# Placing GpSimd's per-group work in a linear-attention loop, and two buffers for the joined keys and values

## The chip, the cores and the metric

The kernel runs on one core of a Trainium2 chip. The metric is the device time of one execution in microseconds. TensorE (matmuls and transpositions), VectorE, ScalarE, GpSimd and SyncE (DMA) each follow a program of their own and wait for one another with semaphores.

## What is computed

The reference is a stack of four layers of cross-attention and feed-forward over 4096 tokens of width 128, each added to x through a tanh gate. Only the joint between the feed-forward of layer 2 and the attention of layer 3 matters here:

```python
# layer 2, feed-forward: two experts per token; their outputs are combined and normalised
out = jnp.einsum('bse,bsed->bsd', gate_probs, expert_out)
out = (out - mu) / jnp.sqrt(var + EPS) * ln_g + ln_b
x = x + jnp.tanh(g_ffn[2]) * out
# layer 3, attention, linear in the sequence; 8 heads of 64, a null key and value ahead of the others
q = layer_norm(_layernorm(x) @ Wq, ln_q_g, ln_q_b)
k, v = jnp.split(context @ Wkv, 2, axis=-1)
q = softmax(q, axis=-1) * 8.0            # over the head's width
k = softmax(k, axis=2)                   # over the keys
ctx = jnp.einsum('bhnd,bhne->bhde', k, v)
out = layer_norm(jnp.einsum('bhnd,bhde->bhne', q, ctx), ln_out_g, ln_out_b)
x = x + jnp.tanh(g_xattn[3]) * (out @ Wout)
```

The last feed-forward's router (top 2 of 8 experts) follows on this x.

## The kernel before

The 4096 tokens are 32 tiles of 128. `linear_programs` (from L2023) runs one software pipeline on all engines: `for i in range(FIRST, NT + 9)`, with FIRST = -17 and NT = 32. In iteration i each engine works off a fixed list of steps, each for a tile at its own distance from i, and a step does nothing when its tile doesn't exist. The order of the steps on an engine is written out by hand, and a wait holds up all that is behind it on the same engine. Four tiles make a group; `quad(t)` (L2096) gives the group of t when t is its last tile, and otherwise none, so a step called with `quad(i + 9)` runs in one of four iterations.

Three strands meet in the loop.

The first, class `Combine` (L1420 to L1552), finishes layer 2. SyncE loads both experts' rows (`load_rows`, 16 DMAs, after all of them are stored). ScalarE's `scale` (L1473) weighs the two rows of a tile's tokens, GpSimd's `total` (L1482) adds them for a group of four tiles (one operation on 512 columns), VectorE's `row_moments` and `row_mean` (L1489, L1495) take mean and variance of a tile, GpSimd's `root` (L1501, four short operations with waits between) makes scale and offset for a group, ScalarE's `normal` (L1514) applies them to a tile, and GpSimd's `update` (L1521, two operations on 512 columns) adds the group to x. Then VectorE takes the moments of x (`x_moments_of`, `x_mean_of`) and ScalarE an epsilon from them (`x_eps_of`).

The second is the attention. For keys: TensorE `keys`, VectorE `key_maximum` and `key_centred` (L2499 and L2502), ScalarE `key_exponents`, TensorE `values`, `turn_keys` and `keys_values`. VectorE's `combined` (L2519) joins the result with GpSimd's `null_values` (L2166) into `cmb`, `key_denominators` (L2528) makes the reciprocals `rk`, and GpSimd's `key_norm` (L2149) multiplies the two into a ring `cms`. There is one `cmb` and one `rk`, so `combined` of tile t waits until `key_norm` of tile t - 1 is done. For queries: `turn_x`, `queries`, VectorE `query_offset` and `query_maximum`, GpSimd `query_centred` (L2158), ScalarE `query_exponents` (which makes `pq`), TensorE `turn_queries` and `outputs`, and the steps behind it to `residual`, which adds to x. `qc`, which `query_centred` writes, is single: the next one waits until ScalarE has read it.

The third is the router of the last feed-forward: VectorE's `choose` at i = 3 modulo 4, GpSimd's `prefix` and `roots_on_pool` at i = 0 modulo 4, and two indirect DMAs of GpSimd per tile from i = 9 on (`scatter_tile`).

GpSimd's list for iteration i (L2186 to L2197) is:

```python
            query_centred(i + 2)
            key_norm(key_tile(i) - 2)
            router.prefix(pool, quad(i - 5))
            router.scatter_tile(pool, i - 9)
            roots(i)
            before.update(pool, quad(i + 9))
            shifted(i + 3)
            null_values(key_tile(i))
            router.roots_on_pool(pool, quad(i - 1))
            before.root(pool, quad(i + 13))
            before.total(pool, quad(i + 17))
```

`key_tile(i)` is i + 3. By these distances `update`, `root` and `total` all run at i = 2 modulo 4. `row_moments` and `row_mean` take tile i + 13 on VectorE, `normal` tile i + 9 and `scale` tile i + 17 on ScalarE. `normal` stands there between `query_exponents` and `turned_outputs`; `scale` stands behind `x_eps_of`.

Of the kernel before, what the change touches and what calls it, by code (L numbers as in the profile page):

```python
# [10 lines left out]
ALU = mybir.AluOpType  # L11
# [3 lines left out]
P = 128  # L15
# [95 lines left out]
def reused(eng, sem, value):  # L111

    if not isinstance(value, int) or value > 0:
        eng.wait_ge(sem, value)
# [1908 lines left out]
def linear_programs(nc, core, ph, before, gate, wq_dram, wkv_dram, null_kv, lnq_g, lnq_b, lno_g, lno_b, wout_dram, r, wr_dram, cap, route_gate):  # L2023

    HD = 64
    H = 8
    I = H * HD
    J = I // P
# [2 lines left out]
    LEAD = KEY_LEAD  # L2031
    EARLY = KEY_EARLY
    RING = LEAD + 2
    FIRST = -17
    wq = ph.sb("wq", [P, I])
    wqm = ph.sb("wqm", [P, 2])
    wqc = ph.sb("wqc", [P, I])
# [29 lines left out]
    kS = ph.sb("kS", [P, I])  # L2067
    v = ph.sb("v", [P, H, E1])
    nvt = ph.sb("nvt", [P, 2, J, E1])
    cmb = ph.sb("cmb", [P, 2, J, E1])  # L2070
    rk = ph.sb("rk", [P, 2, J])
    cms = ph.sb("cms", [P, RING, 2, J, E1])
    qT = ph.sb("qT", [P, J, 2, S])
    rq = ph.sb("rq", [P, 2, J])
# [21 lines left out]
    def quad(t):  # L2096

        return t // 4 if t % 4 == 3 else -1
# [30 lines left out]
    def gpsimd(pool):  # L2129
        pool.memset(half[:, :], -0.5).then_inc(s["filled"], 1)  # L2130
        pool.memset(ones[:, :], 1.0).then_inc(s["filled"], 1)
        pool.memset(v[:, :, HD:E1], 1.0).then_inc(s["filled"], 1)
        pool.wait_ge(s["w_in"], 16 * W_DMAS)
        pool.wait_ge(s["filled"], 3)
        pool.wait_ge(s["nv_scaled"], 2)
        pool.wait_ge(s["shift_ready"], 1)

        def roots(t):

            if not -AHEAD <= t < NT:  # L2140
                return
            if is_tile(t + AHEAD):
                pool.wait_ge(s["ve_ready"], t + AHEAD + 1)
            if is_tile(t):
                pool.wait_ge(s["vo_ready"], t + 1)
            own = slice(0 if is_tile(t + AHEAD) else 1, 2 if is_tile(t) else 1)
            pool.tensor_tensor(root[:, t + AHEAD, own], var[:, t + AHEAD, own], half[:, own], ALU.pow).then_inc(s["roots_ready"], 1)

        def key_norm(t):  # L2149

            if not is_tile(t):
                return
            pool.wait_ge(s["rk_ready"], t + 1)
            reused(pool, s["o_ps"], t - RING + 1)
            pool.tensor_tensor(cms[:, t % RING, :, :, :], cmb[:, :, :, :], rk[:, :, :].unsqueeze(3).broadcast_to([P, 2, J, E1]), ALU.mult
                               ).then_inc(s["cms_ready"], 1)

        def query_centred(t):  # L2158
            if not is_tile(t):
                return  # L2160
            pool.wait_ge(s["mq_ready"], t + 1)
            reused(pool, s["pq_ready"], t)
            pool.tensor_tensor(qc[:, :, :], qb[:, t % 2, :, :], nmq[:, :].unsqueeze(2).broadcast_to([P, H, HD]), ALU.add
                               ).then_inc(s["qc_ready"], 1)

        def null_values(t):  # L2166
            if not is_tile(t):
                return
            pool.wait_ge(s["ek_ready"], 2 * t + 2)
            reused(pool, s["cmb_ready"], t)  # L2170
            en = ek[:, I:I + H].rearrange("p (j b) -> p b j", b=2)
            pool.tensor_tensor(nvt[:, :, :, :], en.unsqueeze(3).broadcast_to([P, 2, J, E1]),
                               nv[:, :].unsqueeze(1).unsqueeze(1).broadcast_to([P, 2, J, E1]), ALU.mult).then_inc(s["nvt_ready"], 1)

        def shifted(t):
            if not is_tile(t):
                return
            pool.wait_ge(s["xnT_ps"], t + 1)
            pool.wait_ge(s["qsq_ready"], t + 1)
            pool.wait_ge(before.s["xbn_ready"], t + 1)  # L2180
            pool.tensor_tensor(core.x[:, t, :], core.x[:, t, :], shift[:, :], ALU.add).then_inc(s["x_shifted"], 1)

        for k in range(EARLY):
            key_norm(k - 2)
            null_values(k)
        for i in range(FIRST, NT + 9):  # L2186
# [6 lines that stand above are left out]
            shifted(i + 3)  # L2193
            null_values(key_tile(i))
            router.roots_on_pool(pool, quad(i - 1))
            before.root(pool, quad(i + 13))
            before.total(pool, quad(i + 17))  # L2197
        router.scattered(pool)

    def tensor(pe):  # L2200
# [172 lines left out]
    def scalar(act):  # L2373
# [67 lines left out]
        for i in range(FIRST, NT + 9):  # L2441
            k = key_tile(i)
            turned_keys(k - 1)
            query_exponents(i + 1)
            before.normal(act, i + 9)
            turned_outputs(i - 1)
            key_exponents(k)
            turned_queries(i + 1)
            values(k)
            turned_x(i + 5)  # L2450
            output_variance(i)
            before.x_eps_of(act, i + 5)
            before.scale(act, i + 17)
            router.turned(act, quad(i - 3), ps_t)
            router.normalise(act, quad(i - 2))
        router.exponents(act, 1.0)

    def vector(dve):
# [60 lines left out]
        def combined(t):  # L2519
            if not is_tile(t):  # L2520
                return
            dve.wait_ge(s["cm_ps"], t + 1)
            dve.wait_ge(s["nvt_ready"], t + 1)
            reused(dve, s["cms_ready"], t)
            V.tensor_tensor(cmb[:, :, :, :].rearrange("p b j e -> p b (j e)"), ps_cm[:, :, 0:J * E1],
                            nvt[:, :, :, :].rearrange("p b j e -> p b (j e)"), ALU.add).then_inc(s["cmb_ready"], 1)

        def key_denominators(t):  # L2528
            if not is_tile(t):
                return  # L2530
            dve.wait_ge(s["cmb_ready"], t + 1)
            V.reciprocal(rk[:, :, :], cmb[:, :, :, HD]).then_inc(s["rk_ready"], 1)

        def query_offset(t):
            if not is_tile(t):
# [60 lines left out]
        for i in range(FIRST, NT + 9):  # L2596
            k = key_tile(i)
            query_maximum(i + 2)
            query_denominators(i)
            outputs(i)  # L2600
            query_squares(i + 4)
            query_variance(i + 4)
            key_maximum(k)
            output_moments(i)
            key_centred(k)
            output_mean(i)
            query_offset(i + 3)
            combined(k - 1)
            before.row_moments(dve, i + 13)
            residual(i - 1)  # L2610
            before.x_moments_of(dve, i + 5)
            before.row_mean(dve, i + 13)
            router.read(dve, quad(i - 4), ps_l)
            router.slots(dve, quad(i - 5), ps_l)
            key_denominators(k - 1)
            before.x_mean_of(dve, i + 5)
            summed(i - 1)
            router.choose(dve, quad(i - 4))
            router.aggregate(dve, i - 1, s["summed"])
            router.offsets(dve, quad(i - 2))  # L2620
# [143 lines left out]
```

## Time and profile before

| | |
|---|---|
| three runs | 1686.43, 1688.52, 1692.43 us; median 1688.52 |
| profiled execution | 1691.86 us, span 1690.1 us |
| busy share of the span | TensorE 73%, VectorE 57%, ScalarE 43%, GpSimd 50% |
| granted TensorE clock, mean | 0.866 of full |

The span is the time from the first to the last instruction of the profiled execution; the time beside it includes what lies around. In the page's letters PE is TensorE (PEld its weight loads), DVE is VectorE, ACT is ScalarE and POOL is GpSimd. Shares over the whole span mix stages with different limits, so the rows below are all from the loop just described and the stretch ahead of it. A row of a timeline ends with the idle time of its engine just before it and the engine, tile and line that ended this idle time, where there was any to speak of.

### The profile page before, as it was taken

To read this page: it belongs to the slowest core of one execution; us is meant where nothing else is said; L and a number is where in the kernel's file an instruction comes from. 1 tells how busy PE (TensorE), PEld (TensorE's weight loads), DVE (VectorE), ACT (ScalarE), POOL (GpSimd) and SP (SyncE) were. 2 spreads that over 40 slices of the span, in tenths; PEclk is the share of its full clock that TensorE was granted. 3 is DMA by queue.
4 is the path that set the end of the run, shared out by engine and by line. 5 is a ranking of instruction groups with operands and counts; after the bars stand their busy time and mean duration, and the time that the engine had idled before them with its cause. 6 is when DMAs were issued, how large, how long until landed. Compare 5 with 4: busy or idle time off the path is not lost. (4 is left out here: it accounts for less than half of the span.)

```text
span 1690.1 us, 36142 instructions
## 1 busy us (share of the span) xinstructions
PE 1236.2 (73%) x11766; PEld 995.4 (59%) x11766; DVE 957.3 (57%) x2772; ACT 727.6 (43%) x1774; POOL 853.2 (50%) x1123
## 2 busy tenths in 40 slices
PE   3888872936888597554189894878888844999991
PEld 2666662934666475443178774556666633888881
DVE  3877761246999676465422223777778831444444
ACT  2765640314888354442033334555545521222222
POOL 1446564425777134555434444667777762333334
PEclk9998885976999899775589997999899966999996
DMA  5322202634333002011267764000000002222215
GB/s 132 109 87 87 73 15 77 195 90 117 112 102 89 13 1 59 10 38 41 89 191 196 198 194 114 2 2 9 14 18 15 18 28 77 57 78 65 75 36 154
DMA packets 156239, 130.06 MB, mean 77 GB/s; under 512 B 21531, under 2 KB 133933, under 8 KB 156081
## 3 DMA queue, kind: packets, MB, share of 16 engines
q1 hardware_dynamic: 142672, 105.23, 22.2%
q0 software_dynamic: 11264, 21.07, 3.7%
q8 instruction: 88, 1.44, 0.4%
q10 hardware_dynamic: 2144, 1.75, 0.3%
q14 instruction: 71, 0.57, 0.1%
HBM read 89.77 MB, written 40.57 MB: 77 GB/s over the span
## 5 line engine op out<-in xcount | busy, mean ns | idle before, releaser
L1342 POOL DMA_INDIRECT l_rows_out<-l3e_y,l3e_target x80 | 77.7, 971 | 177.1 <-DVE l3e_y L1330 164.9
L1298 ACT ACTIVATE l3e_sT<-l3e_ps_h 128x256 f32<-128x256 f32 x160 | 61.3, 383 | 178.6 <-PE l3e_ps_h L1269 149.8
L1342 POOL DMA_INDIRECT l_rows_out<-l2e_y,l2e_target x80 | 77.8, 972 | 111.1 <-DVE l2e_y L1328 95.0
L1316 DVE TENSOR_TENSOR l3e_hT<-l3e_sT,l3e_ps_h 128x256 f32<-128x256 f32 x160 | 67.4, 421 | 98.9 <-ACT l3e_sT L1298 97.0
L1295 ACT ACTIVATE l2e_hT<-l2e_ps_h,l2e_b 128x256 f32<-128x256 f32 x160 | 66.6, 473 | 110.2 <-PE l2e_ps_h L1264 105.1
L1268 PE MATMUL l3e_ps_h<-l3e_xT,l3e_w 128*128 128x256 f32 x320 | 100.8, 397 | 4.9 <-DVE l3e_xT L1307 0.6
L1269 PE MATMUL l3e_ps_h<-l3e_xT,l3e_w 128*128 128x256 f32 x320 | 96.1, 382 | 0.0
L1066 POOL DMA_INDIRECT l_rows_in<-l2a_rt_rows,l2f_slot x64 | 62.8, 982 | 65.3 <-DVE l2f_slot L1056 47.1
L1278 PE MATMUL l2e_ps_y<-l2e_w,l2e_hT 128*128 128x128 f32 x640 | 80.0, 278 | 0.5 <-issue 0.4
L1264 PE MATMUL l2e_ps_h<-l2e_xT,l2e_w 128*128 128x256 f32 x320 | 78.0, 388 | 0.7 <-DVE l2e_xT L1307 0.6
L1278 PE MATMUL l3e_ps_y<-l3e_w,l3e_hT 128*128 128x128 f32 x640 | 78.0, 275 | 0.0
L1278 PEld LDWEIGHTS l2e_ps_y<-l2e_w,l2e_hT 128*128 128x128 f32 x640 | 75.8, 194 | 1.1 <-issue 0.8
L347 POOL TENSOR_TENSOR l1a_side<-l1a_side,l1a_neg 128x1024 f32<-128x1024 f32 x32 | 75.8, 2370 | 0.0
L1278 PEld LDWEIGHTS l3e_ps_y<-l3e_w,l3e_hT 128*128 128x128 f32 x640 | 74.7, 192 | 0.1
L1066 POOL DMA_INDIRECT l_rows_in<-l3a_rt_rows,l3f_slot x64 | 64.6, 1009 | 19.2 <-issue 18.6
L338 POOL TENSOR_TENSOR l0a_kbd<-l0a_kT,l0a_own 128x512 f32<-128x512 f32 x32 | 34.4, 1074 | 77.1 <-ACT l0a_kT L503 76.8
L1268 PEld LDWEIGHTS l3e_ps_h<-l3e_xT,l3e_w 128*128 128x128 f32 x320 | 53.5, 192 | 27.2 <-DVE l3e_hT L1316 20.0
L1269 PEld LDWEIGHTS l3e_ps_h<-l3e_xT,l3e_w 128*128 128x128 f32 x320 | 61.5, 192 | 8.6
L1264 PEld LDWEIGHTS l2e_ps_h<-l2e_xT,l2e_w 128*128 128x128 f32 x320 | 59.4, 196 | 8.0 <-issue 1.0
L428 PE MATMUL l0a_ps_t<-ident,l0a_p 128*128 128x128 f32 x256 | 43.8, 299 | 21.9 <-DVE l0a_rt_spot L1043 11.9
L338 POOL TENSOR_TENSOR l1a_kbd<-l1a_kT,l1a_own 128x512 f32<-128x512 f32 x32 | 34.2, 1070 | 47.5 <-ACT l1a_kT L503 47.5
L1307 DVE COPY l2e_xT<-l2e_ps_x 128x256 f32<-128x256 f32 x40 | 17.0, 425 | 68.5 <-PE l2e_ps_x L1254 31.5
(524 smaller groups left out, 3760.0 us busy)
## 6 DMA issues: line engine op xcount, KB each, us to landing
l2e_w<-in_L_ffn_w SPq DMA_DIRECT2D x80, 256.0 KB
l1a_side<-in_fside_Bx16xSxS SPq DMA_DIRECT2D x32, 512.0 KB, 3.7
l0e_w<-in_L_ffn_w SPq DMA_DIRECT2D x32, 256.0 KB
l_rows_in<-l0a_fill_rows SPq DMA_DIRECT2D x14, 528.0 KB, 2.7
l_rows_out<-l0a_fill_rows SPq DMA_DIRECT2D x12, 512.0 KB
l3e_w<-in_L_ffn_W SPq DMA_DIRECT2D x24, 256.0 KB
l2e_rows<-l_rows_in SPq DMA_DIRECT2D x40, 132.0 KB
l3e_rows<-l_rows_in SPq DMA_DIRECT2D x40, 132.0 KB
```

Source lines behind the costliest of these rows:

```text
L338: pool.tensor_tensor(kbd[:, t % 2, :, :, :], kT[:, :, :].unsqueeze(2).broadcast_to([P, 2, HG, S]), own[:, :].unsqueeze(1).unsqueeze(3).bro ...
L347: pool.tensor_tensor(buf, buf, neg[:, t, :].unsqueeze(1).broadcast_to([P, H16, S]), ALU.add).then_inc(s["side_ready"], 1)
L428: last = nc.tensor.transpose(ps_t[:, j, :], p[:, 2 * j:2 * j + 2, :].rearrange("q a k -> q (a k)"), core.ident[:, :])
L1066: pool.indirect_dma_start(out=r.rows_in, out_offset=bass.IndirectOffsetOnAxis(ap=r.slot[:, k, t:t + 1], axis=0), in_=self.rows[:, t, k, :] ...
L1264: nc.tensor.matmul(ps_h[f][:, 0:CHUNK], w1[:, k, f * P:(f + 1) * P], xT[:, b, :], start=True, stop=True).then_inc(h_ps, 1)
L1268: nc.tensor.matmul(ps_h[f % 2][:, 0:CHUNK], w1[:, k, f * P:(f + 1) * P], xT[:, b, :], start=True, stop=True)
L1269: nc.tensor.matmul(ps_h[2 + f % 2][:, 0:CHUNK], w3[:, k, f * P:(f + 1) * P], xT[:, b, :], start=True, stop=True).then_inc(h_ps, 1)
L1278: last = nc.tensor.matmul(ps_y[a][:, 0:D], hT[:, b, f, a * P:(a + 1) * P], w2[:, k, f, :], start=(f == 0), stop=(f == FC - 1))
L1295: nc.scalar.activation(hT[:, b, f, :], ps_h[f][:, 0:CHUNK], act_func, **bias).then_inc(h_ready, 1)
L1298: nc.scalar.activation(sT[:, f % 2, :], ps_h[f % 2][:, 0:CHUNK], act_func).then_inc(s_ready, 1)
L1316: nc.vector.tensor_tensor(hT[:, b, f, :], sT[:, f % 2, :], ps_h[2 + f % 2][:, 0:CHUNK], ALU.mult).then_inc(h_ready, 1)
L1342: pool.indirect_dma_start(out=r.rows_out, out_offset=bass.IndirectOffsetOnAxis(ap=target[:, c % 2, a:a + 1], axis=0), in_=y[:, c % 2, a, : ...
```

## The change

The steps of `Combine` get other distances: `root` goes from i + 13 to i + 14, `total` and `scale` from i + 17 to i + 20, `row_moments` and `row_mean` from i + 13 to i + 14; `update` and `normal` stay at i + 9. With this `update` runs at i = 2 modulo 4, `total` at i = 3 modulo 4 and `root` at i = 1 modulo 4, each in an iteration of its own. The loop begins three iterations earlier, at -20, for the first scales. `cmb` and `rk` get a second buffer, used by even and odd tiles in turn, and `combined` waits for the `key_norm` of the tile before the last one.

```diff
--- before.py
+++ after.py
@@ -2031,7 +2031,7 @@
     LEAD = KEY_LEAD
     EARLY = KEY_EARLY
     RING = LEAD + 2
-    FIRST = -17
+    FIRST = -20
     wq = ph.sb("wq", [P, I])
     wqm = ph.sb("wqm", [P, 2])
     wqc = ph.sb("wqc", [P, I])
@@ -2067,8 +2067,8 @@
     kS = ph.sb("kS", [P, I])
     v = ph.sb("v", [P, H, E1])
     nvt = ph.sb("nvt", [P, 2, J, E1])
-    cmb = ph.sb("cmb", [P, 2, J, E1])
-    rk = ph.sb("rk", [P, 2, J])
+    cmb = ph.sb("cmb", [P, 2, 2, J, E1])
+    rk = ph.sb("rk", [P, 2, 2, J])
     cms = ph.sb("cms", [P, RING, 2, J, E1])
     qT = ph.sb("qT", [P, J, 2, S])
     rq = ph.sb("rq", [P, 2, J])
@@ -2152,7 +2152,7 @@
                 return
             pool.wait_ge(s["rk_ready"], t + 1)
             reused(pool, s["o_ps"], t - RING + 1)
-            pool.tensor_tensor(cms[:, t % RING, :, :, :], cmb[:, :, :, :], rk[:, :, :].unsqueeze(3).broadcast_to([P, 2, J, E1]), ALU.mult
+            pool.tensor_tensor(cms[:, t % RING, :, :, :], cmb[:, t % 2, :, :, :], rk[:, t % 2, :, :].unsqueeze(3).broadcast_to([P, 2, J, E1]), ALU.mult
                                ).then_inc(s["cms_ready"], 1)
 
         def query_centred(t):
@@ -2193,8 +2193,8 @@
             shifted(i + 3)
             null_values(key_tile(i))
             router.roots_on_pool(pool, quad(i - 1))
-            before.root(pool, quad(i + 13))
-            before.total(pool, quad(i + 17))
+            before.root(pool, quad(i + 14))
+            before.total(pool, quad(i + 20))
         router.scattered(pool)
 
     def tensor(pe):
@@ -2450,7 +2450,7 @@
             turned_x(i + 5)
             output_variance(i)
             before.x_eps_of(act, i + 5)
-            before.scale(act, i + 17)
+            before.scale(act, i + 20)
             router.turned(act, quad(i - 3), ps_t)
             router.normalise(act, quad(i - 2))
         router.exponents(act, 1.0)
@@ -2521,15 +2521,15 @@
                 return
             dve.wait_ge(s["cm_ps"], t + 1)
             dve.wait_ge(s["nvt_ready"], t + 1)
-            reused(dve, s["cms_ready"], t)
-            V.tensor_tensor(cmb[:, :, :, :].rearrange("p b j e -> p b (j e)"), ps_cm[:, :, 0:J * E1],
+            reused(dve, s["cms_ready"], t - 1)
+            V.tensor_tensor(cmb[:, t % 2, :, :, :].rearrange("p b j e -> p b (j e)"), ps_cm[:, :, 0:J * E1],
                             nvt[:, :, :, :].rearrange("p b j e -> p b (j e)"), ALU.add).then_inc(s["cmb_ready"], 1)
 
         def key_denominators(t):
             if not is_tile(t):
                 return
             dve.wait_ge(s["cmb_ready"], t + 1)
-            V.reciprocal(rk[:, :, :], cmb[:, :, :, HD]).then_inc(s["rk_ready"], 1)
+            V.reciprocal(rk[:, t % 2, :, :], cmb[:, t % 2, :, :, HD]).then_inc(s["rk_ready"], 1)
 
         def query_offset(t):
             if not is_tile(t):
@@ -2606,10 +2606,10 @@
             output_mean(i)
             query_offset(i + 3)
             combined(k - 1)
-            before.row_moments(dve, i + 13)
+            before.row_moments(dve, i + 14)
             residual(i - 1)
             before.x_moments_of(dve, i + 5)
-            before.row_mean(dve, i + 13)
+            before.row_mean(dve, i + 14)
             router.read(dve, quad(i - 4), ps_l)
             router.slots(dve, quad(i - 5), ps_l)
             key_denominators(k - 1)
```

## Rows read from the trace of the kernel before

**Rows 1.** Windows: stretch, length, busy us of PE, PEld, DVE, ACT, POOL; PEclk, DMA.

```profile
1092.90:1129.06 36.16, 29.50 (x401) 22.30 (x400) 29.00 (x89) 21.88 (x57) 23.52 (x31) 0.95 0.01 2
1129.06:1167.91 38.85, 31.62 (x416) 23.84 (x415) 31.30 (x104) 22.50 (x58) 26.30 (x35) 0.96 0.02 5
1167.91:1209.95 42.04, 34.68 (x415) 26.04 (x415) 31.84 (x104) 22.39 (x58) 32.51 (x41) 0.88 0.05 15
...
1249.86:1291.37 41.51, 34.63 (x416) 26.08 (x416) 31.80 (x98) 20.06 (x50) 31.29 (x41) 0.88 0.05 15
```

**Rows 2.** Windows of single iterations, i = 14 to 17, 22 to 25.

```profile
1209.95:1222.38 12.43, 8.06 (x137) 6.20 (x137) 8.81 (x24) 6.50 (x17) 11.62 (x15) 0.94 0.04 12
1222.38:1232.35 9.97, 9.86 (x87) 7.95 (x91) 5.99 (x24) 3.70 (x11) 6.28 (x9) 0.73 0.05 15
1232.35:1242.16 9.81, 8.01 (x135) 6.09 (x129) 9.46 (x33) 5.03 (x13) 8.28 (x14) 1.00 0.06 17
1242.16:1249.86 7.70, 6.66 (x71) 4.76 (x71) 7.34 (x23) 5.65 (x14) 6.30 (x9) 1.00 0.05 18
1291.37:1300.67 9.30, 8.98 (x146) 7.21 (x145) 8.22 (x21) 5.30 (x13) 8.73 (x9) 1.00 0.05 16
1300.67:1309.58 8.91, 7.36 (x103) 5.48 (x102) 7.83 (x26) 4.24 (x10) 6.29 (x9) 1.00 0.06 18
1309.58:1320.59 11.01, 8.60 (x99) 6.19 (x99) 9.30 (x31) 4.04 (x10) 8.24 (x14) 0.85 0.04 13
1320.59:1328.09 7.50, 6.75 (x78) 4.75 (x70) 6.96 (x21) 5.53 (x14) 6.30 (x8) 1.00 0.07 21
```

**Rows 3.** Timeline, GpSimd: start, us, engine, line, operation, tiles, [idle before].

```profile
1218.23 1.07 POOL L2172 TENSOR_TENSOR l3a_nvt<-l3a_ek,l3a_nv 128x520 f32<-128x520 f32 x1
1219.27 0.23 POOL L1507 TENSOR_SCALAR l2c_veps<-l2c_moments 128x4 f32<-128x4 f32 x1
...
1221.16 1.26 POOL L1487 TENSOR_TENSOR l2c_got<-l2c_got 128x512 f32<-128x512 f32 x1
1222.38 1.04 POOL L2163 TENSOR_TENSOR l3a_qc<-l3a_qb,l3a_nmq 128x512 f32<-128x512 f32 x1
```

**Rows 4.** Timeline, ScalarE and VectorE, at the start of i = 15.

```profile
1221.24 0.49 ACT L1518 ACTIVATE l2c_got<-l2c_got,l2c_nmr,l2c_rstd 128x128 f32<-128x128 f32 x1 [3.91 <-POOL l2c_nmr L1512]
...
1224.56 0.70 DVE L2525 TENSOR_TENSOR l3a_cmb<-l3a_ps_cm,l3a_nvt 128x520 f32<-128x520 f32 x1 [3.79 <-POOL l3a_cms L2155]
```

**Rows 5.** List of waits, 1078.5 to 1343.5: us in total, times, longest.

```profile
DVE l3a_cmb L2525 <- POOL l3a_cms L2155: 21.1, 9, 3.9
ACT l2c_got L1518 <- POOL l2c_nmr L1512: 19.6, 5, 4.1
```

**Rows 6.** Timeline, GpSimd's query_centred opening i = 2, 6, 10, 18, 24.

```profile
1092.90 1.04 POOL L2163 TENSOR_TENSOR l3a_qc<-l3a_qb,l3a_nmq 128x512 f32<-128x512 f32 x1 [0.64 <-ACT l3a_pq L2419]
...
1129.06 1.04 POOL L2163 TENSOR_TENSOR l3a_qc<-l3a_qb,l3a_nmq 128x512 f32<-128x512 f32 x1 [1.81 <-ACT l3a_pq L2419]
...
1167.91 1.05 POOL L2163 TENSOR_TENSOR l3a_qc<-l3a_qb,l3a_nmq 128x512 f32<-128x512 f32 x1 [1.28 <-ACT l3a_pq L2419]
...
1249.86 1.04 POOL L2163 TENSOR_TENSOR l3a_qc<-l3a_qb,l3a_nmq 128x512 f32<-128x512 f32 x1 [0.91 <-ACT l3a_pq L2419]
...
1309.58 1.04 POOL L2163 TENSOR_TENSOR l3a_qc<-l3a_qb,l3a_nmq 128x512 f32<-128x512 f32 x1 [2.14 <-DVE l3a_nmq L2548]
```

**Rows 7.** VectorE, L2499: timeline, and its group (busy, mean ns).

```profile
1209.63 0.21 DVE L2499 TENSOR_SCALAR l3a_nmk<-l3a_nmk,l3a_nnk 128x8 f32<-128x8 f32 x1
...
1218.32 1.01 DVE L2499 TENSOR_SCALAR l3a_nmk<-l3a_nmk,l3a_nnk 128x8 f32<-128x8 f32 x1
...
L2499 DVE TENSOR_SCALAR l3a_nmk<-l3a_nmk,l3a_nnk 128x8 f32<-128x8 f32 x28 | 19.5, 698 | 0.0
```

**Rows 8.** Timeline, lead-in: GpSimd's update 0, ScalarE's normal of tile 4.

```profile
1044.59 1.26 POOL L1529 TENSOR_TENSOR l2c_got<-l2c_got,l2c_lnp 128x512 f32<-128x512 f32 x1 [2.38 <-ACT l2c_got L1518]
...
1049.26 0.49 ACT L1518 ACTIVATE l2c_got<-l2c_got,l2c_nmr,l2c_rstd 128x128 f32<-128x128 f32 x1 [4.25 <-POOL l2c_nmr L1512]
```

## The prediction

> **What bounds the kernel now.** I first split the span into its stages and found the stage that the change touches, the attention of the last layer, from about 1025 to 1402 us. It is a loop over 32 tiles that all engines walk in the same order; I count its iterations by i, and call the start of an iteration the start of `query_centred` (L2163) on GpSimd. I took the stretches of four iterations from i = 2 on as windows [rows 1]: 36.16 us for i = 2 to 5, 38.85 for 6 to 9, 42.04 for 10 to 13 and 41.51 for 18 to 21. Then I took single iterations [rows 2]: those of i = 14 to 17 (12.43, 9.97, 9.81, 7.70, together 39.91) and of i = 22 to 25 (9.30, 8.91, 11.01, 7.50, together 36.72). The second set is a control that the kernel holds in itself: from i = 19 on there is no root and no total left to do, while update, scatter, choice and prefix go on.
>
> The long iteration is the one with i = 2 modulo 4, since update, root and total of a group of four tiles all fall into it. GpSimd is busy for 11.62 of its 12.43 us [rows 2]. The order of its last steps [rows 3] says who waits: null values at 1218.23, the root from 1219.27 to 1221.16, the total to 1222.38, and only then the next `query_centred`. Others stand still for this [rows 4]: ScalarE's first `normal` of the next group idles 3.91 us for the root's last product, with the copy that TensorE needs queued behind it (TensorE is busy for only 8.06 of the 12.43 us [rows 2]); VectorE's `combined` idles 3.79 us until `key_norm` has read the single `cmb`. The list of waits shows the pattern [rows 5]: ScalarE waited 19.6 us in 5 such places between i = 0 and i = 27, VectorE 21.1 us in 9. These waits lie beside one another, so they are one delay, not several. What follows is slow too: after its pause TensorE's granted clock is 0.73 of full in i = 15, between the levels 1.2 and 2.4 GHz, and 1.00 in the control's i = 23 [rows 2].
>
> **The change, part by part.** Times are for the profiled execution, span 1690.1 us, 1691.86 us with what lies around it. That is 3.34 above the median of the three runs, 1688.52; I work out a saving and take it from both.
>
> Taken out of i = 2 modulo 4: root and total, 1219.27 to 1222.38, 3.11 us [rows 3]. The update stays. With GpSimd busy nearly throughout, 12.43 - 3.11 = 9.32; the control has 9.30 for such an iteration [rows 2]. I take 9.3 from i = 10 on, and 3.11 less for i = 2 and 6.
>
> Put in at i = 1 modulo 4: the root, 1.89 us (four short instructions and their gaps, 1219.27 to 1221.16 [rows 3]). GpSimd's cover there is its wait for `pq` at the end of the iteration: 1.28 us at i = 9, 0.91 at i = 17, 1.81 at i = 5, before the scatter has begun [rows 6]. What sticks out is 0.6, 1.0 and 0.1 us. So i = 13 (8.1 now, by the same wait as i = 9) becomes 8.7, and i = 17, 7.70 now, becomes 8.7. Without any cover it would be 1.89 each. Its inputs, the row means of tile i + 14, come from VectorE in the same iteration ahead of `key_denominators`, and its result is wanted two iterations later, so the 3.91 us wait goes altogether. Late next is GpSimd itself.
>
> Put in at i = 3 modulo 4: the total, 1.22 us (1221.16 to 1222.38 [rows 3]). At i = 23 GpSimd waits 2.14 us for VectorE at the end [rows 6], which hides it whole, so from below it costs nothing: 8.91 us. From above it holds VectorE up for its own length: 8.91 + 1.22 = 10.13. I take 9.6 for i = 11, because at i = 15 to 23 VectorE is the one waited for and the total reads the same memory, and 8.9 for i = 15 and 19, for in the new order the last total falls at i = 11. The total waits for ScalarE's `scale` of tile i + 20 in the same iteration, queued behind `x_eps_of`; behind that wait stand the next `query_centred` and with it TensorE's queries. In the trace the scale follows `output_variance` by about the length of GpSimd's root, shift and null values, so I price that wait at nothing, with the 1.22 as its upper bound too.
>
> The rule in the way: VectorE's `key_centred` step on 128x8 values (L2499) lasts 0.21 us where GpSimd is idle and 1.01 us where it begins beside GpSimd's null values [rows 3, 7]. Its mean over 28 is 0.70, so most of them are held up. The router's choice is made of such steps. The Trainium skill, page "SBUF — State Buffer", section "Who interferes with whom", says that a VectorE operation with two inputs in SBUF, or in a two-port mode, and a GpSimd operation share a port pair which the first to start holds to its end. By that rule the trace agrees, and it speaks against putting the total beside the choice: the sum by it takes the upper value, 10.13 instead of 9.6 at i = 11 and 1.22 instead of 0.6 at i = 7, 1.1 us less gain in all; by the trace's cover alone (8.91, and nothing at i = 7) it would be 1.3 more.
>
> The two buffers of `cmb` and `rk`: `combined` of a tile no longer waits for `key_norm` of the tile before. Of the 21.1 us [rows 5] most coincides with the root's delay and is counted there. What is left is VectorE's lead in the iterations where GpSimd is late; I give it 0.5 us from i = 22 on, between 0 and 1. The wider tiles add no instruction.
>
> Three more iterations at the front contain scales only, which ScalarE does while nothing else is ready. In the lead-in ScalarE waits 4.25 us for the second root [rows 8] with the copy of the first turned tile behind it. In the new order that root is made in time, but it and a total stand ahead of update 0 on GpSimd: 3.11 us, of which the 2.38 that GpSimd idles there now [rows 8] cover most, and the total waits about 0.5 for a scale. So the update comes 3.11 - 2.38 + 0.5 = 1.2 us later, the bound on one side; on the other I allow 1.5 us of the 4.25. I take 0.7 earlier, nearer to the gain, since the longest wait of the lead-in disappears. Iterations -2 to 1 lose 3.11 at i = -2, most of it beside other waits, and gain a root at i = 1, where only 0.64 us [rows 6] cover it: 1.3 more at worst, 1.5 less at best. I take 1.0 less, because the idle time of later iterations [rows 6] takes up such an excess.
>
> i = 0 modulo 4 (prefix and router roots) is not touched: 9.81 at i = 16 and 11.01 at i = 24, where TensorE's clock is 1.00 and 0.85 [rows 2]. I take the middle, 10.5, and 11.0 for i = 20; both ends are kept.
>
> The sum, each against [rows 1, 2]:
> - lead-in and i = -2 to 1: 0.7 + 1.0 = 1.7
> - i = 2 to 5: 3.11 less, 0.1 more for the root; the total beyond the 0.64 of cover [rows 6] 0.6 more, the lag after the stall 0.3 less: 2.7
> - i = 6 to 9: 3.11 less, 0.6 more for the root, 0.6 for the total: 1.9
> - i = 10 to 13: 9.3 + 9.6 + 10.5 + 8.7 = 38.1 against 42.04: 3.9
> - i = 14 to 17: 9.3 + 8.9 + 10.5 + 8.7 = 37.4 against 39.91: 2.5
> - i = 18 to 21: 9.3 + 8.9 + 11.0 + 7.5 = 36.7 against 41.51: 4.8
> - from i = 22: 0.5
>
> Together 18.0 us: 1691.86 - 18.0 = 1673.9 for a profiled execution, 1688.52 - 18.0 = 1670.5 for the median. With every lower value (9.81 for i = 0 modulo 4, 8.91 for all i = 3 modulo 4, the better lead-in) about 24.7 are saved, 1663.8; with every upper one (10.1, 11.0, 9.6, the worse lead-in) about 6.7, 1681.8. That is the forecast's own range.
>
> **The rivals.**
> 1. The moved work comes back in full. GpSimd is the bound, and five roots (i = 1 to 17) and four totals (i = -1 to 11) cost their whole 5 x 1.89 + 4 x 1.22 = 14.3 us, where the sum above holds some 5.5 of it: 8.8 less gain, 1679.3, and up to 1684 if the lead-in also goes the wrong way. For it: GpSimd idles only 0.57 of the 9.30 us of i = 22 [rows 2]. Against it: the 1.28 and 2.14 us waits [rows 6] are real cover.
> 2. The chain through TensorE, ScalarE and VectorE sets these iterations, and the root was merely the last to end. Then only the few tenths between GpSimd and the others come back: about 1.5 us saved, 1687. For it: VectorE is busy for 9.46 of 9.81 us in i = 16. Against it: i = 22 and 23 run in 18.21 where i = 14 and 15 take 22.40, with the same choice, update and scatter [rows 2].
> 3. The other side: freed from waiting for `key_norm`, VectorE runs into GpSimd more often. L2499 has a mean of 0.70 us over 28 executions [rows 7]; if every one took 1.01, 28 x 0.31 = 8.7 us more; choice held by a total twice, 2.4; and the longer chain leaves TensorE waiting so that the clock stays down, 9.97 instead of 8.91 in five places, 5.3. On top of rival 1 that is 1679.3 + 16.4 = 1696. It decides from about 9 us of such holding on, and only if the cover is gone too. For it: [rows 7]. Against it: VectorE only moves ahead where GpSimd is busy anyway.
> 4. More gain than forecast: the clock stays up through i = 0 modulo 4 and the choice fits into the time that `combined` gives back: 1660.
>
> **How the numbers follow.** Chances: forecast 0.63, rival 1 0.15, rival 2 0.08, rival 3 0.06, rival 4 0.08. About 0.3%, 5 us, is what a measurement of this kernel can tell from no change, so faster means under 1683.5: the forecast, rival 4 and most of rival 1, 0.84; within: rival 2, the end of rival 1 and half of the milder forms of rival 3, 0.11; slower 0.05. The range 1662 to 1684 leaves out rivals 2 and 3, a little of 1, and most of 4: 0.2.
>
> **What would show it.** In the changed profile the ScalarE wait for the root's product in the loop must be gone; the iterations with i = 2 modulo 4 should last about 9.3 us and end with null values, GpSimd without idle time; those with i = 1 modulo 4 about 8.7 with the root in them; i = 15 and 19 about 9 at a clock near 1.00. If i = 3 modulo 4 lasts 10 us or more with VectorE steps of over a microsecond beside the total, it is the port. If the stretch from i = 10 to 21 is not at least 6 us shorter, GpSimd was not what the others waited for, and the prediction is wrong.

## The result, and the profile after

The changed kernel takes 1661.01 us in the median (nine runs, 1649.32 to 1665.77), against 1686.26 for the kernel before (ten runs beside it): a ratio of 0.9841, 95% interval 0.9817 to 0.9864, 27 us by the ratio. Its profiled execution takes 1661.39 us, span 1659.7, which is 30.4 less than the span before. The forecast was 1670.5, the range 1662 to 1684: the time lies 1 us below the range. What follows finds out where the 9 to 11 us more came from.

Part of the 30.4 has nothing to do with the change: the last matmuls of the experts ahead of this attention begin 1.50 us earlier (1022.31 before, 1020.81 after), and in other executions up to 12 us earlier. So I measure **the stage**, from these matmuls to the `query_centred` that opens i = 29. Timelines of the kernel before, and then of the changed kernel:

```profile
1022.31 1.95 PE L1278 MATMUL l2e_ps_y<-l2e_w,l2e_hT 128*128 128x128 f32 x16
...
1354.15 1.04 POOL L2163 TENSOR_TENSOR l3a_qc<-l3a_qb,l3a_nmq 128x512 f32<-128x512 f32 x1
```

```profile
1020.81 1.95 PE L1278 MATMUL l2e_ps_y<-l2e_w,l2e_hT 128*128 128x128 f32 x16
...
1323.87 1.04 POOL L2163 TENSOR_TENSOR l3a_qc<-l3a_qb,l3a_nmq 128x512 f32<-128x512 f32 x1
```

331.84 and 303.06 us: 28.78 less. The windows of four iterations (as in [rows 1]: i = 2 to 5, 6 to 9, 10 to 13, 18 to 21), in the changed kernel:

```profile
1091.12:1121.16 30.04, 27.45 (x366) 20.09 (x365) 28.13 (x86) 21.11 (x55) 23.42 (x32) 1.00 0.01 2
1121.16:1158.35 37.19, 32.44 (x445) 24.20 (x444) 32.72 (x105) 22.80 (x59) 26.29 (x36) 0.95 0.02 6
1158.35:1195.42 37.07, 31.89 (x421) 23.75 (x414) 32.29 (x105) 21.45 (x54) 32.38 (x42) 0.95 0.05 16
1229.92:1263.27 33.35, 29.42 (x383) 22.20 (x383) 29.26 (x94) 19.45 (x48) 29.59 (x38) 1.00 0.06 18
```

Single iterations (as in [rows 2]): i = 11 and 12, i = 14 to 17, i = 23 and 24. The granted clock, third number from the end, is 1.00 in all but i = 12:

```profile
1167.66:1175.61 7.95, 6.94 (x101) 5.14 (x100) 7.50 (x32) 4.53 (x13) 7.46 (x9) 1.00 0.06 19
1175.61:1186.78 11.17, 8.55 (x101) 6.05 (x99) 9.27 (x26) 4.39 (x11) 8.26 (x15) 0.85 0.04 14
1195.42:1204.76 9.34, 9.16 (x120) 7.50 (x121) 7.26 (x24) 5.48 (x13) 8.79 (x11) 1.00 0.05 16
1204.76:1211.48 6.72, 5.49 (x68) 3.80 (x70) 6.22 (x30) 3.31 (x10) 6.23 (x9) 1.00 0.07 23
1211.48:1221.27 9.79, 8.06 (x135) 6.14 (x131) 9.22 (x28) 5.08 (x13) 8.26 (x14) 1.00 0.05 17
1221.27:1229.92 8.65, 7.44 (x100) 5.42 (x101) 8.29 (x26) 6.36 (x15) 7.94 (x13) 1.00 0.05 18
1272.58:1280.37 7.79, 7.33 (x103) 5.48 (x102) 7.38 (x26) 4.12 (x10) 6.28 (x9) 1.00 0.07 21
1280.37:1290.05 9.68, 7.37 (x102) 5.34 (x99) 9.22 (x31) 4.23 (x10) 8.23 (x14) 1.00 0.05 17
```

In the timelines, i = 14 ends with null values and the root stands at the end of i = 17 (GpSimd, compare [rows 3]); `normal` and `combined`, which idled 3.91 and 3.79 us in [rows 4], start with no idle time before them:

```profile
1201.75 0.48 ACT L1518 ACTIVATE l2c_got<-l2c_got,l2c_nmr,l2c_rstd 128x128 f32<-128x128 f32 x1
...
1203.73 1.07 POOL L2172 TENSOR_TENSOR l3a_nvt<-l3a_ek,l3a_nv 128x520 f32<-128x520 f32 x1
1204.76 1.04 POOL L2163 TENSOR_TENSOR l3a_qc<-l3a_qb,l3a_nmq 128x512 f32<-128x512 f32 x1
...
1204.89 0.70 DVE L2525 TENSOR_TENSOR l3a_cmb<-l3a_ps_cm,l3a_nvt 128x520 f32<-128x520 f32 x1
...
1228.03 0.23 POOL L1507 TENSOR_SCALAR l2c_veps<-l2c_moments 128x4 f32<-128x4 f32 x1
...
1229.76 0.20 POOL L1512 TENSOR_TENSOR l2c_nmr<-l2c_gap,l2c_rstd 128x4 f32<-128x4 f32 x1
```

Of the two groups of [rows 5], VectorE's wait for `key_norm` is gone from the list of waits, and ScalarE's wait for the root is 2.2 us in two places of the lead-in. GpSimd's waits of [rows 6] at the openings of i = 6, 10 and 18 are gone too, and the 2.14 us at i = 24 are 1.03.

### The profile page after: what moved, and what is told of

Its sections match the earlier page's. It is cut to its first block and busy times, and to the rows that moved or that the text cites. A ratio compares the mean times of both kernels' runs of the same rounds, so it can differ in the third digit from the quotient of the medians.

```text
span 1659.7 us, 36142 instructions
## 1 busy us (share of the span) xinstructions
PE 1224.2 (74%) x11766; PEld 985.2 (59%) x11766; DVE 957.3 (58%) x2772; ACT 727.9 (44%) x1774; POOL 854.2 (51%) x1123
## 3 DMA queue, kind: packets, MB, share of 16 engines
q8 instruction: 88, 1.44, 0.4%
```

## The experiments

The ratios are to runs of the kernel before beside each; the stage is that of the profiled execution, with its starts and ends read as above.

| kernel | median, us | ratio, 95% interval | stage, us |
|---|---|---|---|
| before | 1686.26 | 1 | 331.84 |
| changed | 1661.01 | 0.9841 [0.9817, 0.9864] | 303.06 |
| changed, again | 1657.44 | 0.9850 [0.9825, 0.9874] | 303.22 |
| spread alone | 1675.99 | 0.9902 [0.9866, 0.9937] | 318.61 |
| buffers alone | 1685.36 | 0.9975 [0.9951, 0.9999] | 331.79 |
| root left at i = 2 modulo 4 | 1688.13 | 0.9986 [0.9967, 1.0005] | 328.38 |
| root there, a group earlier | 1660.07 | 0.9860 [0.9828, 0.9892] | 311.46 |
| total at i = 0 modulo 4 | 1658.37 | 0.9816 [0.9784, 0.9848] | 303.21 |
| total on VectorE | 1652.77 | 0.9823 [0.9796, 0.9849] | 297.30 |
| that, and most of the root | 1655.54 | 0.9840 [0.9811, 0.9869] | 303.42 |
| prefix ahead of key norm | 1653.47 | 0.9781 [0.9757, 0.9805] | 296.68 |
| that, and total on VectorE | 1655.87 | 0.9799 [0.9768, 0.9831] | 298.55 |

**The spread alone** (the changed kernel with these lines as before):

```diff
-    cmb = ph.sb("cmb", [P, 2, 2, J, E1])
-    rk = ph.sb("rk", [P, 2, 2, J])
+    cmb = ph.sb("cmb", [P, 2, J, E1])
+    rk = ph.sb("rk", [P, 2, J])
...
-            reused(dve, s["cms_ready"], t - 1)
+            reused(dve, s["cms_ready"], t)
```

> The changed kernel, but with one buffer of the joined keys and values and of their reciprocals, as before. Theory A (the gain beyond the forecast comes from the second buffer, which lets VectorE run the choice ahead): the iterations with i = 3 modulo 4 last about 8.9 us at i = 15 and 19, as i = 23 of the kernel before, instead of 6.72 and 6.71; those with i = 0 modulo 4 last 10.5 to 11.0 instead of 9.8; VectorE's wait for key_norm is back in the list of waits; time about 1670 us. Rival B (the spread alone does it, since the clock stays up once the stall is gone): i = 15 and 19 last about 6.7, i = 16 about 9.8, time about 1661 us.

Theory A holds. The windows of i = 15 and 16:

```profile
1213.85:1222.76 8.91, 6.66 (x97) 4.74 (x95) 6.42 (x25) 4.01 (x11) 6.31 (x8) 1.00 0.05 17
1222.76:1233.81 11.05, 8.62 (x99) 6.19 (x99) 9.50 (x33) 4.30 (x11) 8.28 (x13) 0.85 0.05 15
```

8.91 is the length of the control's i = 23 before [rows 2], to the hundredth. For i = 16 the theory's length came too, but the runs below show that these iterations change their clock in the same kernel, so it speaks for nothing by itself. The timeline of i = 15 (VectorE and GpSimd) says what is in it:

```profile
1216.05 0.70 DVE L2525 TENSOR_TENSOR l3a_cmb<-l3a_ps_cm,l3a_nvt 128x520 f32<-128x520 f32 x1 [2.11 <-POOL l3a_cms L2155]
...
1218.41 0.76 POOL L2147 TENSOR_TENSOR l3a_root<-l3a_var,l3a_half 128x2 f32<-128x2 f32 x1
1218.99 1.68 DVE L996 SCALAR_TENSOR_TENSOR l3a_rt_lg<-l3a_rt_picks,l3a_rt_lg 128x32 f32<-128x32 f32 x1
1219.12 0.47 POOL L2181 TENSOR_TENSOR x<-x,l3a_shift 128x128 f32<-128x128 f32 x1
1219.54 1.08 POOL L2172 TENSOR_TENSOR l3a_nvt<-l3a_ek,l3a_nv 128x520 f32<-128x520 f32 x1
...
1222.76 1.04 POOL L2163 TENSOR_TENSOR l3a_qc<-l3a_qb,l3a_nmq 128x512 f32<-128x512 f32 x1 [2.14 <-DVE l3a_nmq L2548]
```

`combined` waits 2.11 us for `key_norm`, and so the choice starts that much later; by then GpSimd has left the scatter for its root, shift and null values, and one step of the choice (L996) takes 1.68 us and ends as the null values do. `query_centred` then waits 2.14 us for VectorE. In the changed kernel the choice lies beside the scatter and L996 takes 0.19 us:

```profile
1207.75 0.19 DVE L996 SCALAR_TENSOR_TENSOR l3a_rt_lg<-l3a_rt_picks,l3a_rt_lg 128x32 f32<-128x32 f32 x1
```

So the second buffer removes 2.11 us of waiting and 1.49 of being held, of which GpSimd's idle 2.14 us show in the iteration.

**The buffers alone** (the kernel before with two of `cmb` and `rk`):

```diff
-    cmb = ph.sb("cmb", [P, 2, J, E1])
-    rk = ph.sb("rk", [P, 2, J])
+    cmb = ph.sb("cmb", [P, 2, 2, J, E1])
+    rk = ph.sb("rk", [P, 2, 2, J])
...
-            reused(dve, s["cms_ready"], t)
+            reused(dve, s["cms_ready"], t - 1)
```

> The kernel before with two buffers of the joined keys and values and of their reciprocals, root and total where they were. Theory A (the second buffer is worth much by itself): i = 23 falls from 8.91 to about 7.8 and i = 24 from 11.01 to about 9.7, the iterations with i = 2 modulo 4 stay at 12.4 with ScalarE's wait of some 3.9 us for the root, i = 15 falls from 9.97 to 8 or 8.5; together 6 to 10 us, time 1676 to 1680 us. Rival B (the buffer is worth about the 0.5 us of the forecast, up to 1): i = 23 and 24 as in the kernel before, time 1685 to 1686 us.

Neither theory holds whole: the time is B's, i = 23 falls to 7.78 as A says, but i = 15 does not fall: 10.70 us, 0.73 more than before. The window of i = 15 and TensorE's timeline at its start:

```profile
1223.72:1234.42 10.70, 10.70 (x78) 8.39 (x78) 5.77 (x28) 3.52 (x10) 6.30 (x8) 0.63 0.05 14
```

```profile
1223.69 1.09 PE L2295 MATMUL l3a_ps_t<-ident,l3a_pq 128*128 128x128 f32 x4 [4.20 <-ACT l3a_oT L2405]
...
1226.14 2.05 PE L2334 MATMUL l3a_ps_ym<-l3a_w_out,l3a_oT 128*128 128x128 f32 x8
```

With the root where it was, TensorE stands 4.20 us for the copy behind `normal`, comes back at the lower of its two levels (L2334 takes 2.05 us; 1.06 or 1.14 at full clock), and is then the busy engine, 10.70 of 10.70 us. VectorE's lead is worth nothing there. What i = 12 and 20 gain (9.82 and 9.83 against 11.43 and 11.47), i = 7, 11, 15 and 19 give back (44.47 against 40.22). The stage is unchanged; by the runs it is 4 us less, with an interval from 0 to 8.

**The root left where it was**, total, scale and buffers as changed:

```diff
-            before.root(pool, quad(i + 14))
+            before.root(pool, quad(i + 13))
...
-            before.row_moments(dve, i + 14)
+            before.row_moments(dve, i + 13)
...
-            before.row_mean(dve, i + 14)
+            before.row_mean(dve, i + 13)
```

> The changed kernel, but with the root and its row moments and means an iteration later, at i = 2 modulo 4 as before; total, scale and the two buffers as changed. Theory A (the root in the long iteration makes ScalarE and TensorE stand): i = 2 modulo 4 lasts 9.3 + 1.9 = 11.2 us, i = 1 modulo 4 about 7.7 instead of 8.65, ScalarE waits 2 to 3 us for the root's last product at i = 3 modulo 4, and the clock falls behind it; seven groups by about 1 us, and up to 1 us more in each for the clock: 1668 to 1675 us. Rival B (GpSimd is the bound everywhere and nothing covers the root): what i = 2 modulo 4 gains i = 1 modulo 4 loses, time about 1661 us.

Theory A in kind, and far more in size: nearly the whole gain is gone. The windows of i = 14 and 15, and ScalarE's timeline:

```profile
1208.80:1220.00 11.20, 7.97 (x136) 6.17 (x135) 10.28 (x27) 4.72 (x12) 10.39 (x13) 1.00 0.05 14
1220.00:1231.32 11.32, 10.05 (x78) 7.84 (x78) 5.57 (x29) 4.66 (x12) 6.29 (x9) 0.70 0.04 13
```

```profile
1220.08 0.49 ACT L1518 ACTIVATE l2c_got<-l2c_got,l2c_nmr,l2c_rstd 128x128 f32<-128x128 f32 x1 [3.96 <-POOL l2c_nmr L1512]
```

The total's 1.23 us leave i = 14 (12.43 to 11.20), and i = 15 takes them back, since ScalarE still waits 3.96 us. Moving the root is worth 25 us of the stage, total and buffers without it 3.5.

**The root there, but a group earlier**, with FIRST at -24 and row moments and means at i + 17:

```diff
-            before.root(pool, quad(i + 14))
-            before.total(pool, quad(i + 20))
+            before.root(pool, quad(i + 17))
+            before.total(pool, quad(i + 24))
...
-            before.scale(act, i + 20)
+            before.scale(act, i + 24)
```

> The changed kernel with the root back in the iterations with i = 2 modulo 4, but one group of four tiles earlier (its moments at i + 17), so that its result is wanted five iterations later and not in the next one; total and scale go four iterations further ahead, at i + 24. Theory A (what the root costs at i = 2 modulo 4 is ScalarE's wait for its result, with the copy for TensorE behind it, and TensorE's low clock after that pause): i = 2 modulo 4 lasts 11.2 us up to i = 14, i = 1 modulo 4 7.7 to 8.1, i = 3 modulo 4 stays at 6.7 to 8.0 with a clock of 1.00, no wait of ScalarE for the root's product; against the changed kernel about 9 us more in the former and 4.7 less in the latter and in the total of i = 11: 1664 to 1668 us. Rival B (the long iteration on GpSimd by itself makes TensorE stand): i = 3 modulo 4 lasts 10.6 to 11.4 at a clock of 0.70, as with the root late, and the time is 1680 to 1688 us.

Theory A. The windows of i = 14 and 15:

```profile
1190.76:1201.98 11.22, 10.87 (x158) 8.79 (x158) 10.31 (x27) 6.66 (x17) 10.41 (x14) 1.00 0.04 14
1201.98:1208.72 6.74, 4.61 (x70) 3.23 (x72) 6.28 (x27) 2.84 (x9) 6.25 (x8) 1.00 0.07 23
```

The same four steps at the same place give the same 11.2 us, but nobody waits for them, TensorE is busy for 10.87 of them, and i = 15 takes 6.74. From i = 6 to 17 this kernel needs 108.86 us and the changed one 108.76. So it is not the length of GpSimd's iteration that costs, but that ScalarE wanted its last result at once. Its stage is 8 us longer in other places (i = 2 to 5 alone 5.8); the runs don't separate the two kernels.

**The total at i = 0 modulo 4:**

```diff
-            before.total(pool, quad(i + 20))
+            before.total(pool, quad(i + 19))
```

> The changed kernel with the total an iteration later, at i = 0 modulo 4 (one before the other), beside the router's roots and not beside the choice. In the changed kernel i = 11 and 12 last 7.95 + 11.17 = 19.12 us with a total in i = 11, i = 15 and 16 last 6.72 + 9.79 = 16.51 without: 2.6 us for an operation of about 1.2. Theory A (the total counts by GpSimd's time alone, and the slow iteration behind it has another cause): i = 11 falls to 6.7, i = 12 rises to 11.2 or 12.4, time 1660 to 1662 us. Rival B (beside the choice the total holds VectorE up and costs twice): i = 11 and 12 together about 17.7, four or five such places, time about 1655 us.

For the pair it was about the time is rival B's, i = 11 and 12 take 17.74 us instead of 19.12, but not for its reason. The total costs about its own length in either place: i = 11 is 1.23 us shorter without it, and i = 12, with it, takes 11.02 at full clock, against 9.81 with the total on VectorE (below):

```profile
1171.78:1182.80 11.02, 9.25 (x146) 7.19 (x145) 10.42 (x32) 5.54 (x14) 9.49 (x15) 1.00 0.05 15
```

What the pair gains is the clock at i = 12, which is 0.85 in the changed kernel. There TensorE's pause for the router's prefix sums is 2.54 us long, here 1.32. But i = 4 takes 9.20 instead of 7.72, and i = 16, which does not differ from that of the changed kernel, 11.46 instead of 9.79: over all, the same stage.

**The changed kernel again:**

> The changed kernel itself, beside the others on the same chip. Its iterations with i = 0 modulo 4 came in two lengths at the same code, 9.8 us at a clock of 1.00 and 11.0 to 11.5 at 0.85. If the level is fixed by the order of the work, i = 16, 20 and 24 last 9.8, 9.8 and 9.7 again and i = 8 and 12 11.4 and 11.2; if it varies from execution to execution, one or more of the five come out at the other length. Time about 1661 us.

It varies: i = 8 takes 9.78 here (11.38 in the first profile), i = 24 10.78 (9.68); i = 12 is slow in both. TensorE's timelines of i = 16, first the changed kernel, then the one with the total at i = 0 modulo 4, show what is behind the two lengths:

```profile
1214.30 0.41 PE L1033 MATMUL l3a_ps_ym<-l3a_rt_running,l3a_rt_ones 128*128 128x32 f32 x2 [1.32 <-POOL l3a_rt_running L1020]
1214.54 1.14 PE L2334 MATMUL l3a_ps_ym<-l3a_w_out,l3a_oT 128*128 128x128 f32 x8
```

```profile
1210.74 0.57 PE L1033 MATMUL l3a_ps_ym<-l3a_rt_running,l3a_rt_ones 128*128 128x32 f32 x2 [1.32 <-POOL l3a_rt_running L1020]
1211.13 2.06 PE L2334 MATMUL l3a_ps_ym<-l3a_w_out,l3a_oT 128*128 128x128 f32 x8
```

The same pause of 1.32 us for the router's prefix sums, and behind it once the full and once the lower clock. The changed kernel's own i = 8 has a pause of 1.40 us in both executions, at 11.38 and at 9.78 us.

**The total on VectorE**, and then **most of the root too** (only the power stays on GpSimd; the lines with `row_eps` and `offsets` are in the second alone, where `root` keeps its third instruction):

```diff
-            before.total(pool, quad(i + 20))
...
             output_mean(i)
+            before.offsets(dve, quad(i + 13))
...
             residual(i - 1)
+            before.total(dve, quad(i + 19))
...
             key_denominators(k - 1)
+            before.row_eps(dve, quad(i + 14))
```

> The changed kernel with the total done by VectorE, at i = 0 modulo 4 behind the residual, and not by GpSimd. Theory A (GpSimd is what bounds the iterations with i = 3 modulo 4, and the total in them delays the choice's successor as well): i = 7 and 11 last about 6.7 to 7.3, i = 11 and 12 together about 16.5 to 17.7 instead of 19.12, VectorE's 0.7 us at i = 0 modulo 4 costs nothing; 4 to 6 us less than the changed kernel, 1655 to 1657 us. Rival B (VectorE's added step lengthens the iterations with i = 0 modulo 4 by its own length or more, since TensorE's projection waits for what stands behind it): no gain, 1660 to 1663 us.

> As the run with the total on VectorE, and of the root only the power stays on GpSimd: the sum with epsilon and the product that follow and precede it go to VectorE. Theory A (GpSimd binds): the iterations with i = 1 modulo 4 fall from 8.65 to 7.8 at i = 17 and to 8.1 at i = 9 and 13, where ScalarE's queries come next; 2 to 3 us less than the run with the total alone moved, 1652 to 1655 us. Rival B (something else binds there): as the run with the total alone moved.

In its profile the first goes as theory A says: i = 11 and 12 take 6.72 + 9.81 = 16.53 us, and the stage falls by 5.8; VectorE needs 0.68 us for the step where GpSimd needed 1.26. The second loses it all again in the stage, against both theories. The runs separate neither from the changed kernel, nor the two from each other. i = 17 falls to 7.84, but i = 15 rises to 8.24 and i = 16 to 11.72. Its timeline at i = 15:

```profile
1193.95 1.67 DVE L987 TENSOR_TENSOR l3a_rt_eq<-l3a_rt_eq,l3a_rt_order 128x32 f32<-128x32 f32 x1
...
1194.50 1.06 POOL L2182 TENSOR_TENSOR l3a_nvt<-l3a_ek,l3a_nv 128x520 f32<-128x520 f32 x1
1197.04 1.04 POOL L2173 TENSOR_TENSOR l3a_qc<-l3a_qb,l3a_nmq 128x512 f32<-128x512 f32 x1 [1.47 <-DVE l3a_nmq L2557]
```

With less for GpSimd to do and more for VectorE, VectorE is further behind: the choice starts 3.19 us after the iteration's `query_centred`, and 1.89 us after it with the total alone moved. So GpSimd is past its scatter before VectorE has done the choice; a choice step meets the root, shift and null values and is held for 1.67 us, as in the spread alone.

**The prefix ahead of the key norm**, alone and with the total on VectorE:

```diff
-            key_norm(key_tile(i) - 2)
-            router.prefix(pool, quad(i - 5))
+            router.prefix(pool, quad(i - 5))
+            key_norm(key_tile(i) - 2)
```

> The changed kernel with the prefix sums of the router (four short GpSimd steps, 1.04 us together) put ahead of the key norm at i = 0 modulo 4. TensorE waits for these sums 1.3 to 2.6 us in the five such iterations, and the matmuls behind that wait take either 1.06 to 1.14 or up to 2.06 us. Theory A (the pause is what lowers TensorE's clock there): the pause falls by about 1.0 us, all five iterations but perhaps i = 12 run at a clock of 1.00 and last 9.6 to 9.8; against the changed kernel's two profiles (i = 8 to 24 together 51.8 and 51.6 us) 2 to 3 us less, time about 1655 to 1659 us. Rival B (the clock falls for another reason, such as the work of the iterations before): one to three of the five still show 0.85 and last over 10.5 us, time as the changed kernel. Rival C (the key norm, 1 us later, holds up TensorE's outputs): all five are longer by up to 1 us, 5 us more.

> The run with the total on VectorE, and the router's prefix sums ahead of the key norm. Theory A (the pause lowers the clock): i = 8, 12, 16 and 20 stay at 9.8 us, where GpSimd has no idle time left, and i = 24 falls from 10.55 to 9.7; about 1 us less than with the total on VectorE alone, 1650 to 1653 us. Rival C (the late key norm holds TensorE up): 2 to 5 us more than with the total on VectorE alone.

Alone it has the lowest ratio of all: its interval lies wholly below those of both runs of the changed kernel, but the runs don't separate it from the total on VectorE, with this edit or without it. Windows of i = 8, 12 and 16:

```profile
1134.48:1145.11 10.63, 8.56 (x94) 5.96 (x98) 9.71 (x33) 4.78 (x13) 6.22 (x11) 0.84 0.01 2
...
1171.01:1180.17 9.16, 7.36 (x104) 5.58 (x103) 8.62 (x28) 4.50 (x11) 8.28 (x14) 1.00 0.05 17
...
1204.87:1214.08 9.21, 8.40 (x138) 6.51 (x138) 8.73 (x30) 5.10 (x13) 8.31 (x14) 1.00 0.06 18
```

Four of the five iterations run at 1.00, with the pause down from 1.3 or 1.4 to 0.35 or 0.39 us (2.54 to 1.52 at i = 12), and take 9.2 to 9.6 us, as theory A has it for the most part. i = 16 and 20 fall by 0.6 us at the same full clock, most of it because GpSimd's gap ahead of the first scatter shrinks from 0.63 to 0.17 us. But rival B's sign is there as well: i = 8 is at 0.84 with a pause of only 0.39. So the pause is not the whole cause, and since the changed kernel has its slow iterations in other places from one execution to the next, it is not shown that it is the cause at all. With the total on VectorE as well it is not better, against theory A: i = 8, 9, 11 and 12 are longer than with the total moved alone, and the runs don't separate the two.

## Why the prediction was wrong, step by step

The forecast's sum against the profiled stages, us saved:

| part | forecast | changed | spread alone |
|---|---|---|---|
| lead-in, i = -2 to 1 | 1.7 | 0.28 | -2.21 |
| i = 2 to 5 | 2.7 | 6.12 | 5.77 |
| i = 6 to 9 | 1.9 | 1.66 | 0.96 |
| i = 10 to 13 | 3.9 | 4.97 | 2.13 |
| i = 14 to 17 | 2.5 | 5.41 | 1.97 |
| i = 18 to 21 | 4.8 | 8.16 | 4.35 |
| from i = 22 | 0.5 | 2.18 | 0.26 |
| sum | 18.0 | 28.78 | 13.23 |

**The step that failed is the price of the two buffers**, "VectorE's lead in the iterations where GpSimd is late; I give it 0.5 us from i = 22 on, between 0 and 1". On top of the spread they measure 15.6 us of stage, 0.9902 to 0.9841 by the ratios (10 us). The wait they remove was put down as the root's delay, but it outlives the root: with the spread alone `combined` still waited for `key_norm` 11 times, 14.1 us in all, up to i = 27, where [rows 5] has 9 times and 21.1 us. Of the 15.6 us, 8.5 lie in the iterations with i = 3 modulo 4 (i = 7 to 23), where the wait pushes the choice back, and 2.5 in the lead-in; 4.7 lie at i = 0 modulo 4 (i = 8 to 24), where the clock changes in the same kernel too, so that the runs don't show the buffers to be the cause there.

The control misled here. i = 22 to 25 was free of root and total but not of the single buffer. VectorE at i = 23 of the kernel before:

```profile
1302.86 0.70 DVE L2525 TENSOR_TENSOR l3a_cmb<-l3a_ps_cm,l3a_nvt 128x520 f32<-128x520 f32 x1 [0.67 <-POOL l3a_cms L2155]
...
1305.81 1.68 DVE L996 SCALAR_TENSOR_TENSOR l3a_rt_lg<-l3a_rt_picks,l3a_rt_lg 128x32 f32<-128x32 f32 x1
```

So its 8.91 for i = 3 modulo 4 held the very wait, and behind it a choice step of 1.68 us, as in the spread alone. Without them i = 15 and 19 take 6.7 us (forecast 8.9) and i = 11 with the total 7.95 (forecast 9.6). Its 11.01 for i = 24 held no such wait; there the clock was 0.85, and with two buffers i = 24 took 9.68 and 10.78. That i = 16 and 20 came at 9.8 in both executions of the changed kernel (forecast 10.5 and 11.0) is therefore not shown to be the buffers' doing.

Read for the spread alone, the control was right for i = 3 modulo 4: 8.91 and 8.91 where 8.9 stood, and 10.13 at i = 11, the upper value of that term; i = 16 and 20 took 11.05 and 11.41 where 10.5 and 11.0 stood. The port rule that the forecast weighed against the trace is behind the 10.13: at i = 11 L996 is held through the total as well, 1.22 us longer than at i = 15.

```profile
1179.09 2.90 DVE L996 SCALAR_TENSOR_TENSOR l3a_rt_lg<-l3a_rt_picks,l3a_rt_lg 128x32 f32<-128x32 f32 x1
```

Without the buffers the sum had 17.5 us; the spread alone saves 13.2 of the stage and some 16.5 by the ratios. That the two are near is in part luck, for the lead-in and i = 2 to 5 missed in opposite ways.

**The other steps.** i = 2 modulo 4 at 9.3 from i = 10 on: 9.31, 9.34, 9.34. i = 1 modulo 4 at 8.7 with the root in it: 8.64 to 8.66. The stall of ScalarE and VectorE is gone, and by the run with the root left there it was what nearly the whole gain hung on. i = 2 to 5 was mis-sized, 2.7 for about 6: i = 2 itself fell from 12.30 to 7.73 us, 4.57 and not 3.11, and i = 3 from 7.80 to 6.47 instead of rising by the total; the clock of 0.80 that i = 3 had behind the stall is 1.00 now, for which the sum held 0.3 us. The lead-in was mis-sized the other way, 1.7 for 0.3: the update of the first group comes 1.19 us later after the experts, the bound that was given for that side. The total beyond its cover was put at 0.6 or 0.7 us and costs 2.6 at i = 11 and 12 together (19.12 against the 16.53 with the total on VectorE): 1.23 at i = 11, about its own length, and 1.36 at i = 12, where the clock was 0.85 in both executions. The ends of the sum's own range, 24.7 and 6.7 us, don't follow from the terms named beside them, which give about 24 and 9; the miss does not hang on it.

**The rivals.** Rival 4, the clock staying up and the choice fitting in, at 1660, is what came in the main. The choice fits, with the second buffer as what it needs; the clock stayed up at three of the five i = 0 modulo 4 from i = 8 on. Rival 1 shows in part: of the root's 1.89 us i = 17 takes 0.95 back (7.70 to 8.65), and the total costs its length and more. Rival 2 falls: TensorE, ScalarE and VectorE were late because of the root. Rival 3's holding of choice steps is real: the changed kernel escapes it at i = 15 and 19, not at i = 23 (L990 is held there, 1.44 us), and the run with most of the root on VectorE walks into it.

## What to carry to other kernels

A stretch of the old trace that serves as a control must be free of every part of the change, not of one: look which waits it still holds. Ask of a late step not how long it is but who wants its result next and what is queued behind that engine: here the same four instructions at the same place cost 25 us of stage or 8 at most by when their result was wanted. An edit that moves nothing by itself can be worth much on top of another: an engine's lead is worth nothing while another is stalled.

## What the runs showed of the hardware

A VectorE step that is held beside a GpSimd operation mostly ends with that operation, even where GpSimd goes on at once: the L2499 of 1.01 us in [rows 7] ends 0.03 us after the null values of [rows 3], as the root begins. But some steps are held through several operations in a row. In the changed kernel at i = 11 (VectorE and GpSimd):

```profile
1174.38 1.26 POOL L1487 TENSOR_TENSOR l2c_got<-l2c_got 128x512 f32<-128x512 f32 x1
1175.35 2.33 DVE L2499 TENSOR_SCALAR l3a_nmk<-l3a_nmk,l3a_nnk 128x8 f32<-128x8 f32 x1
1175.61 1.03 POOL L2163 TENSOR_TENSOR l3a_qc<-l3a_qb,l3a_nmq 128x512 f32<-128x512 f32 x1
1176.61 1.04 POOL L2155 TENSOR_TENSOR l3a_cms<-l3a_cmb,l3a_rk 128x520 f32<-128x520 f32 x1
1177.62 1.03 POOL L1020 TENSOR_TENSOR l3a_rt_running<-l3a_rt_running,l3a_rt_member 128x8 f32<-128x8 f32 x4
```

L2499, 0.21 us when free, begins beside the total and ends at 1177.68, 0.03 us after the second operation that followed it and beside the start of a third. The Trainium skill, page "SBUF — State Buffer", section "Who interferes with whom", says that the one that issues first holds the shared pair for its instruction while the other blocks; the trace agrees that the step blocks, but here it lost the pair to three operations in a row, and L996 and L987 above likewise, L996 at i = 11 of the spread alone to four. What decides how many is open.

What decides between the two clock levels at i = 0 modulo 4 stays open: the same kernel came at both, 9.78 and 11.38 us at i = 8, and neither the pause for the prefix sums nor the iteration ahead of it settles it alone. It makes up some 1.1 to 1.7 us in each such place.
